# Perceiver layer on 8 cores: one first transfer, centring by VectorE's sum, qk copies ahead of the phases, VectorE rounds all phases

## The chip, the cores and the metric

One Trainium2 chip, all 8 cores, one program. Each core computes two of the 16 batch rows and shares nothing with the others. The metric is the device time in microseconds of the slowest core; lower is better. TensorE is the matmul engine, VectorE (DVE in the profile) and ScalarE (ACT) work on rows of 128 partitions, GpSimd is POOL, SyncE (SP) issues most of the transfers.

## The reference

A perceiver layer on tokens `x` (16 x 32 x 128) with a context of 512 tokens of 96 features. Three residual blocks follow each other:

```python
x = x + xattn(layernorm(x), ctx_768, ...)   # cross attention, FiLM, S4D convolution, FFN
x = x + attn(layernorm(x), ...)             # self attention, quantised to 5 + 10 bits
x = x + ffn(layernorm(x), ...)              # 8 experts, the top 2 of each token
```

The change touches the first block alone. In it, cut to what matters:

```python
Q = (x_text @ Wq).reshape(B, T, 4, 32);  K = (x_vision @ Wk).reshape(B, 512, 4, 32)
scores = einsum('bthd,bghd->bhtg', Q, K) / sqrt(32)       # masked
topv, topi = top_k(scores, 32);  probs = softmax(topv)     # only 32 of 512 stay
c_t = mean over heads of the scattered probs @ (x_vision @ Wv)
# S4D: K[d, l] = 2 Re sum_n dC[d, n] * exp(dtA[d, n] * l), l = 0..31, then a convolution over the tokens
x = layernorm(x_text) * (1 + gate * scale_in) + gate * shift_in ;  y = s4d(x) ...
```

`exp(dtA * l)` has a magnitude exp(l Re(dtA)) and a phase l Im(dtA), which the kernel computes with ScalarE's Exp and Sin tables.

## The kernel before, in words

The kernel is written by hand, engine by engine: each engine has its own block, its instructions run in the order in which they are written, and named semaphores join them. Two batch rows of 32 tokens make 64 tokens on a core; scores have 128 rows (4 heads x 32 tokens) of 512 context tokens for each batch row b.

**Opening.** SyncE issues all loads in one queue (L401 to L417): `query` (the centring matrix and xT), `first` (wq, wkT, head mask), the mask, the two halves of ctxT, and so on to the experts' weights. ScalarE issues `x` and `small`. TensorE multiplies xT by the centring matrix (L748), ScalarE copies the result (xcT, L997), TensorE multiplies by wq (L752), VectorE spreads it over heads (qbd, L480), TensorE multiplies by wkT for both batch rows at once (L755), VectorE copies qk (L487), and TensorE multiplies it by the context, 128x512 scores for each b (L761). Between these products stand fills: products of a constant with itself that nobody reads, `keep_warm(n)` (L724), whose numbers are in `WARM` (L78).

**Phases.** On ScalarE dt = exp(log_dt) (L1000). VectorE multiplies (turns, L483), takes the whole turns off (whole, frac, L484 and L485), and multiplies by the four low powers (kfr, L492); GpSimd multiplies by the six high ones (L1163). The nearest whole number is found by adding and taking away a large constant: `kround`, for the low powers on VectorE (L506), for the high ones in two ScalarE copies (L1022, L1023). GpSimd subtracts (kang, L1166 and L1186), ScalarE takes Sin of it (`turned_angles`, L1013), GpSimd multiplies by the magnitudes (Z), and builds the base Pb (L1188 to L1193) and then ten of the 28 later taps (`terms`); VectorE does the other 18 (L542 to L546) from a copy of Pb that ScalarE puts into PSUM (`s4_base`, L1053).

**Search.** VectorE finds the 32 largest of each row in four rounds: MAX8 finds eight, MATCH_REPLACE8 strikes them (`largest`, `strike`, L496 to L520, alternating between the two b). The counter `search_step` numbers the 16 steps; `found_at` and `struck_at` (L82, L87) say which step is which, and the other engines wait for these numbers. ScalarE writes the exponentials of all scores (L1046), and of the 32 found with their sum (L1052). VectorE multiplies (prob, L530), inverts the sum (rden, L525); ScalarE scales the head mask by it (headsel, L1057); TensorE sums over heads (L801) and on to the FiLM product (L816), which VectorE takes at L557 into xf. The taps end just ahead of that step. Everything behind xf (convolution, FFN, self attention, experts) is not touched.

ScalarE's tables: Exp, Sin, Exp, Gelu, Exp, one load each (`load_table`, L988).

Of the kernel before, what the change touches and what calls it, by code (L numbers as in the profile page):

```python
# [18 lines left out]
ALU = mybir.AluOpType  # L19
# [58 lines left out]
WARM = {"start": 23, "xcT": 10, "q": 12, "qk": 10, "scores": 14}  # L78
# [31 lines left out]
CONST, NCONST = pack({"ident": P, "sel": T, "stacked": TOK, "inverse": 2 * TOK, "halves": 2})  # L110
# [43 lines left out]
def perceiver_layer(nc, ap):  # L154
    with ExitStack() as ctx:
# [23 lines left out]
        ps_base = ps_film  # L179


        query = sb("query", [P, NQUERY])
# [18 lines left out]
        center, xT = (query[:, QUERY[n]] for n in ("center", "xT"))  # L201
        wq, wkT = (first[:, FIRST[n]] for n in ("wq", "wkT"))
        headmask = first[:, FIRST["headmask"]]
        s4 = small[:, SMALL["s4"]].rearrange("p (i n) -> p i n", i=4)
        ident, sel, stacked = (const[:, CONST[n]] for n in ("ident", "sel", "stacked"))
# [10 lines left out]
        ident_tok = const[0:TOK, 0:TOK]  # L216
# [9 lines left out]
        def first_row(name):  # L226
# [18 lines left out]

        qbd = sb("qbd", [P, BC, H, T])
# [104 lines left out]
        whole = sb("whole", [P, NS])  # L351
        frac = sb("frac", [P, NS])
# [23 lines left out]
            "in_query in_first in_x in_small in_ctx0 in_ctx1 in_mask in_tmask in_token in_const in_w in_wlater in_ctxg in_rows in_row0 in_bfilm "  # L376
            "in_wg in_wu in_wd ones_set mask_ready "
            "xcT_ready xcT_sb q_ready qbd_ready qk_ready qk_sb score_ready "
# [18 lines left out]
        def _(sp):  # L397
# [3 lines left out]
            load(query[:], "query", "in_query")  # L401
# [23 lines left out]
        def _(dve):  # L425
# [24 lines left out]

            v.memset(qk[DV:DV + 1].rearrange("p b r -> p (b r)"), 1.0)
# [23 lines left out]

            dve.wait_ge(s["q_ready"], 1)
            dve.wait_ge(s["in_first"], 16)
            q = ps_q[:, D:D + TOK].rearrange("p (b t) -> p b t", b=BC).unsqueeze(2).broadcast_to([P, BC, H, T])
            m = headmask.unsqueeze(1).unsqueeze(3).broadcast_to([P, BC, H, T])
            v.tensor_tensor(qbd[:], q, m, ALU.mult).then_inc(s["qbd_ready"], 1)  # L480
# [5 lines left out]
            dve.wait_ge(s["qk_ready"], 1)  # L486
            v.tensor_copy(qk[0:DV].rearrange("p b r -> p (b r)"), ps_q[0:DV, 256:512]).then_inc(s["qk_sb"], 1)  # L487

# [3 lines left out]
            angles = mark(v.tensor_tensor(kfr[:, low, :], frac[:].unsqueeze(1).broadcast_to([P, BASE, NS]), powers, ALU.mult))  # L492
# [11 lines left out]

            need(angles)
            v.tensor_scalar(kround[:, low, :], kfr[:, low, :], ROUNDER, -ROUNDER, ALU.add, ALU.add).then_inc(s["s4_kround"], 1)  # L506
# [6 lines left out]
            strike(0, 0, ps_score[0][:, :])  # L513
# [797 lines left out]
```

## Time and profile before

| | us |
|---|---|
| time, median of 2 runs | 63.56 (63.48 to 63.63) |
| the profiled execution's own time | 63.44 |
| its span, slowest core (core 1) | 61.6 |
| spans of the 8 cores | 60.9 to 61.6 |
| TensorE busy | 56.6 (92%) |
| VectorE busy | 43.1 (70%) |
| ScalarE busy | 34.7 (56%) |
| GpSimd busy | 25.0 (41%) |

The span runs from the first to the last instruction of the slowest core; what lies around it is launch and end. TensorE's busy time holds hundreds of fills, so its share does not say that it bounds. Starts are in us from the start of the span. When an instruction follows another on its engine without waiting, their times overlap by some 0.06 us.

### The profile page before, as it was taken

How to read it: one execution, taken by the hardware profiler on the slowest of the kernel's cores; microseconds unless marked ns; L12 is line 12 of the kernel's file. 1: busy time of each engine (PE TensorE's matmuls, PEld its weight loads, DVE VectorE, ACT ScalarE, POOL GpSimd, SP SyncE). 2: the span in 40 equal slices, each digit the busy share in tenths (PEclk: the TensorE clock that was granted, in tenths of full speed). 3: DMA queues.
4: the chain of work that ended last, by engine and by line, in shares of the span. 5: the costliest groups of instructions: out<-in, count | busy, mean ns of one | idle time of the engine just before them, and what ended most of it. 6: DMA issues, size and time to landing. Idle time of an engine off the chain costs nothing.

```text
span 61.6 us, 1490 instructions; the slowest of 8 cores (60.9 to 61.6 us)
## 1 busy us (share of the span) xinstructions
PE 56.6 (92%) x525; PEld 41.2 (67%) x525; DVE 43.1 (70%) x176; ACT 34.7 (56%) x116; POOL 25.0 (41%) x39
## 2 busy tenths in 40 slices
PE   5999999998999999999999999999999999897720
PEld 5989748967698999576688776863434735693500
DVE  3246998999999999883676834565699397945320
ACT  0733999999999786779019410243343665552200
POOL 1002894999999998008320370003000012217110
PEclk9999999999999999999999999999999999999996
DMA  0979999899999999899999300000000000000000
GB/s 0 138 124 278 172 186 243 244 314 263 378 348 340 308 367 319 282 362 362 308 340 383 138 21 0 0 0 0 0 0 0 0 0 11 5 0 0 0 0 21
DMA packets 2207, 9.64 MB, mean 156 GB/s; under 512 B 404, under 2 KB 1046, under 8 KB 1816
## 3 DMA queue, kind: packets, MB, share of 16 engines
q1 hardware_dynamic: 1976, 9.37, 50.9%
q10 hardware_dynamic: 224, 0.18, 1.6%
q8 instruction: 4, 0.07, 0.4%
q14 instruction: 3, 0.02, 0.1%
HBM read 9.52 MB, written 0.03 MB: 155 GB/s over the span
## 4 chain that ended last, share of the span: by engine, by line
PE 74%; DVE 15%; issue 3%; ACT 2%; POOL 1%; DVEq 0%
PE ps_film L727 15%; PE ps_score L911 7%; PE ps_q L727 6%; DVE R L503 4%; PE ps L727 4%; PE ps_score L761 3%; PE ps_y L928 3%; DVE top L499 3%; PE ps_score L801 3%; PE ps_film L911 3%; PE ps_q L810 2%; PE ps L857 2%; PE ps_w L781 1%; PE ps_score L935 1%; PE ps L911 1%
## 5 line engine op out<-in xcount | busy, mean ns | idle before, releaser
L727 PE MATMUL ps_film<-const-bfloat16-1.0 128*128 128x128 bf16 x184 | 16.3, 241 | 1.1 <-PEq L1304 0.8
L727 PEld LDWEIGHTS ps_film<-const-bfloat16-1.0 128*128 128x128 bf16 x184 | 13.0, 111 | 4.0 <-issue 1.8
L991 ACT ACT_TABLE_LOAD x5 | 6.4, 1283 | 2.0 <-issue 1.9
L1148 POOL TENSOR_TENSOR rsz<-msz,halfneg 128x1 f32<-128x1 f32 x4 | 2.2, 555 | 11.8 <-ACT junk L1115 11.8
L911 PE MATMUL ps_score<-wg,hT 128*64 128x512 f32 x16 | 4.3, 618 | 0.1
L655 DVE SCALAR_TENSOR_TENSOR sg<-th,ps_score 128x512 f32<-128x512 f32 x4 | 2.7, 687 | 2.4 <-ACT th L1105 2.4
L727 PE MATMUL ps_q<-const-bfloat16-1.0 128*128 128x128 bf16 x63 | 4.4, 221 | 0.0
L727 PEld LDWEIGHTS ps_q<-const-bfloat16-1.0 128*128 128x128 bf16 x63 | 4.0, 103 | 0.2 <-issue 0.2
L1105 ACT ACTIVATE th<-ps_score,rhalf 128x512 f32<-128x512 f32 x4 | 2.7, 684 | 2.4 <-PE ps_score L911 1.4
L503 DVE MATCH_REPLACE8 R<-top,R 128x512 f32<-128x512 f32 x6 | 4.0, 677 | 0.0
L545 DVE SCALAR_TENSOR_TENSOR terms<-Z,ps_film 128x128 f32<-128x128 f32 x18 | 3.9, 277 | 0.0
L499 DVE MAX8 top<-R 128x8 f32<-128x512 f32 x6 | 3.8, 681 | 0.0
L1148 POOL TENSOR_TENSOR rs<-vare,halfneg 64x1 f32<-64x1 f32 x3 | 1.6, 546 | 5.0 <-DVE squared L592 4.0
L1207 POOL TENSOR_TENSOR terms<-Z,Pb 128x512 f32<-128x512 f32 (+1 forms) x4 | 3.4, 864 | 0.2
L1173 POOL TENSOR_TENSOR Z<-cs,mag 128x512 f32<-128x512 f32 (+1 forms) x3 | 3.3, 1090 | 0.0
L1064 ACT ACTIVATE terms<-terms 128x128 f32<-128x128 f32 x10 | 3.0, 299 | 0.1
L1148 POOL TENSOR_TENSOR rhalf<-qms,halfneg 128x1 f32<-128x1 f32 x1 | 0.6, 567 | 5.4 <-DVE qms L646 5.4
L1153 POOL TENSOR_TENSOR ca<-small 128x256 f32<-128x256 f32 x1 | 0.7, 727 | 4.9 <-DMA small<-in_small 4.9
L727 PE MATMUL ps<-const-bfloat16-1.0 128*128 128x128 bf16 x31 | 2.5, 223 | 0.0
L928 PEld LDWEIGHTS ps_y<-wd,prT 128*64 128x64 f32 x32 | 1.8, 137 | 1.0 <-issue 1.0
L928 PE MATMUL ps_y<-wd,prT 128*64 128x128 f32 x32 | 2.1, 275 | 0.2 <-DVE zw L666 0.2
L928 PE MATMUL ps_w<-wd,prT 128*64 128x128 f32 x32 | 2.2, 276 | 0.0
(281 smaller groups left out, 133.6 us busy)
## 6 DMA issues: line engine op xcount, KB each, us to landing
wg<-in_wg SPq DMA_DIRECT2D x1, 2048.0 KB, 16.3
wu<-in_wu SPq DMA_DIRECT2D x1, 2048.0 KB, 21.3
wd<-in_wd SPq DMA_DIRECT2D x1, 2048.0 KB, 26.4
wpack<-in_wpack SPq DMA_DIRECT2D x1, 816.0 KB, 8.3
rows<-in_rows SPq DMA_DIRECT2D x1, 516.0 KB, 11.3
ctxT<-in_ctxT SPq DMA_DIRECT2D x2, 192.0 KB, 5.0
ctxG<-in_ctxG SPq DMA_DIRECT2D x1, 384.0 KB, 8.5
wlater<-in_wlater SPq DMA_DIRECT2D x1, 324.0 KB, 9.6
```

The costliest lines, as they stand in the source:

```text
L499: v.max(top[:, b, r * LANES:(r + 1) * LANES], src).then_inc(s["search_step"], 1)
L503: v.match_replace(R[:, b, :], top[:, b, r * LANES:(r + 1) * LANES], src, TAKEN).then_inc(s["search_step"], 1)
L545: last = v.scalar_tensor_tensor(terms[:, tap, :], Z[:, slot(i)].rearrange("p c n -> p (c n)"), 1.0, ps_base[:, b * 2 * NS:(b + 1) * 2 * NS ...
L655: return mark(v.scalar_tensor_tensor(sg[:, j % 2, :], th[:, j % 2, :], 1.0, ps_gate[j % 2][:, :], ALU.add, ALU.mult))
L727: mm(idle[:, 0:P], unit, unit, start=True, stop=True)
L911: last = mm(ps[j % 2][i * TOK:(i + 1) * TOK, :], hT[:, 0, :], w[:, 2 * j + i, :], start=True, stop=True)
L928: last = mm(ps_z[j % 2][i * TOK:(i + 1) * TOK, 0:D], prT[:, j % 2, c, i * TOK:(i + 1) * TOK], wd[:, 2 * j + i, c, :], start=(c == 0), stop ...
L991: a(nothing[:, n:n + 1], ones[:, 0:1], func)
L1064: a(terms[:, tap, :], terms[:, tap, :], ACT.Copy, accum_out=K[:, tap:tap + 1]).then_inc(s["s4_sums"], 1)
L1148: g.tensor_tensor(dst, src, halfneg[0:dst.shape[0], 0:dst.shape[1]], ALU.pow).then_inc(s[done], 1)
L1173: return g.tensor_tensor(Z[:, part.start + 1:part.stop + 1], cs[:, part], mag[:, part, :].unsqueeze(2).broadcast_to([P, k, 2, NS]), ALU.mult)
L1207: g.tensor_tensor(terms[:, i * BASE + part[0]:i * BASE + part[1], :], z, Pb[:, part[0]:part[1]].rearrange("p b c n -> p b (c n)"), ALU.mul ...
```

## The change

1. `query` is gone as a transfer. xT moves into `first`, the centring matrix into `const`, which lands later. SyncE issues one transfer fewer.
2. Centring: TensorE multiplies xT by a constant matrix of -1/128 (`averages`, set by VectorE), which gives minus the mean, and VectorE adds xT to it (xcT). ScalarE has no part in it.
3. The qk product is split by batch row, into two PSUM banks; VectorE copies the first, ScalarE the second, and ScalarE does so ahead of `dt_`. VectorE's variance steps and mask stand behind qbd.
4. `whole` and `frac` go: the powers multiply `turns` itself. VectorE rounds the high powers too, between the second maximum and the reciprocal, and ScalarE's two copies go.
5. The first round strikes b = 0 before it looks for the largest of b = 1.
6. ScalarE takes the high angles directly behind the low ones, loads Exp, and runs the exponentials of the scores before diag_in and the masks. The copy of the base stands behind the two headsel.
7. GpSimd starts with rs_in and the high product; `ca`, graw come later, and the high kang ahead of graw, Ga and Z.
8. Fewer fills in the opening.

```diff
-WARM = {"start": 23, "xcT": 10, "q": 12, "qk": 10, "scores": 14}
+WARM = {"start": 19, "xcT": 3, "q": 5, "qk": 3, "scores": 14}
...
-QUERY, NQUERY = pack({"center": D, "xT": TOK})
-FIRST, NFIRST = pack({"wq": D, "wkT": DV, "headmask": H})
+FIRST, NFIRST = pack({"xT": TOK, "wq": D, "wkT": DV, "headmask": H})
...
+            v.memset(averages[:], -1.0 / D).then_inc(s["averages_set"], 1)
...
+            dve.wait_ge(s["xcT_ready"], 1)
+            v.tensor_tensor(xcT[:], xT, ps_q[:, 0:TOK], ALU.add).then_inc(s["xcT_sb"], 1)
             dve.wait_ge(s["in_x"], 16)
             step(v.bn_stats(stat[:, 0, :], x[:]))
-            step(v.bn_aggr(mv[:, 0, :], stat[:, 0, :]))
+            known = mark(v.bn_aggr(mv[:, 0, :], stat[:, 0, :]))
+            dve.wait_ge(s["q_ready"], 1)
...
+            v.tensor_tensor(qbd[:], q, m, ALU.mult).then_inc(s["qbd_ready"], 1)
+            need(known)
...
+            dve.wait_ge(s["qk_ready"], 1)
+            v.tensor_copy(qk[0:DV, 0], ps_qk[0][0:DV, 256:256 + P]).then_inc(s["qk0_sb"], 1)
             dve.wait_ge(s["s4_dt"], 1)
-            step(v.tensor_scalar(turns[:], s4[:, 1, :], dt_[:], 1 / (2 * math.pi), ALU.mult, ALU.mult))
-            step(v.tensor_scalar(whole[:], turns[:], ROUNDER, -ROUNDER, ALU.add, ALU.add))
-            v.tensor_tensor(frac[:], turns[:], whole[:], ALU.subtract).then_inc(s["s4_turn"], 1)
+            v.tensor_scalar(turns[:], s4[:, 1, :], dt_[:], 1 / (2 * math.pi), ALU.mult, ALU.mult).then_inc(s["s4_turn"], 1)
...
+            rounded(low)
             dve.wait_ge(s["score_ready"], 1)
             largest(0, 0, ps_score[0][:, :])
+            strike(0, 0, ps_score[0][:, :])
             dve.wait_ge(s["score_ready"], 2)
             largest(1, 0, ps_score[1][:, :])
+            dve.wait_ge(s["s4_kfr"], 1)
+            rounded(slice(BASE, NP_))
...
-            copy(xcT[:], ps_q[:, 0:TOK], "xcT_ready", "xcT_sb")
+            act.wait_ge(s["in_mask"], 16)
+            a(ctxT[DV:DV + 1, 1], mask_u8[DV:DV + 1, 1], ACT.Copy, bias=-MASKED, scale=MASKED).then_inc(s["mask_ready"], 1)
+            copy(qk[0:DV, 1], ps_qk[1][0:DV, 256:256 + P], "qk_ready", "qk1_sb", 2)
...
             turned_angles(0, low)
-            act.wait_ge(s["s4_kfr"], 1)
-            need(mark(a(kround[:, high, :], kfr[:, high, :], ACT.Copy, bias=ROUNDER)))
-            a(kround[:, high, :], kround[:, high, :], ACT.Copy, bias=-ROUNDER).then_inc(s["s4_kround"], 1)
+            turned_angles(1, high)
+            load_table(ACT.Exp)
```

What the engines' programs hold in a row, at the three places where most moves. VectorE from the qk copy into the first round of the search, before and after (kround is the rounding, 256 elements a row for the low powers, 384 for the high ones):

```order
L480 TENSOR_TENSOR qbd<-ps_q,first 128x256
L483 TENSOR_SCALAR turns<-small,dt_ 128x64
L484 TENSOR_SCALAR whole<-turns 128x64
L485 TENSOR_TENSOR frac<-turns,whole 128x64
L487 COPY qk<-ps_q 96x256
L492 TENSOR_TENSOR kfr<-frac,small 128x256
L506 TENSOR_SCALAR kround<-kfr 128x256
L499 MAX top<-ps_score 128x8 x2
L512 RECIPROCAL inv<-inv 128x64
```

```order
L479 COPY qk<-ps_q 96x128
L482 TENSOR_SCALAR turns<-small,dt_ 128x64
L486 TENSOR_TENSOR kfr<-turns,small 128x256
L501 TENSOR_SCALAR kround<-kfr 128x256
L493 MAX top<-ps_score 128x8
L497 MATCH_REPLACE R<-top,ps_score 128x512
L493 MAX top<-ps_score 128x8
L501 TENSOR_SCALAR kround<-kfr 128x384
L513 RECIPROCAL inv<-inv 128x64
L497 MATCH_REPLACE R<-top,ps_score 128x512
```

`whole` and `frac` are gone, one strike stands between the two maxima, and a second rounding ahead of the reciprocal.

ScalarE at the end of the search, before and after (expT gives the sum, ps_film<-Pb is the base for VectorE's taps, headsel the scaled head mask, terms the sums of GpSimd's taps):

```order
L1052 ACTIVATE expT,den<-top,negmax,scale_x 128x32 x2
L973 ACTIVATE ps_film<-Pb 128x512
L1057 ACTIVATE headsel<-selmask,rden 128x32 x2
L1068 ACTIVATE shift<-negmean,rs_in 64x1
L1064 ACTIVATE terms,K<-terms 128x128 x2
```

```order
L1049 ACTIVATE expT,den<-top,negmax,scale_x 128x32 x2
L1053 ACTIVATE headsel<-selmask,rden 128x32 x2
L974 ACTIVATE ps_film<-Pb 128x512
L1065 ACTIVATE shift<-negmean,rs_in 64x1
L1061 ACTIVATE terms,K<-terms 128x128 x2
```

The copy of the base went behind both headsel, whose second waits for VectorE's second reciprocal.

GpSimd from the product for the high powers on, before and after:

```order
L1163 TENSOR_TENSOR kfr<-frac,small 128x384
L1148 TENSOR_TENSOR rs_in<-var_in,halfneg 64x2
L1166 TENSOR_TENSOR kang<-kfr,kround 128x256
L1168 TENSOR_TENSOR Ga<-graw,inv 128x128
L1173 TENSOR_TENSOR Z<-cs,mag 128x512
L1186 TENSOR_TENSOR kang<-kfr,kround 128x384
L1188 TENSOR_TENSOR diff<-Z 128x512
```

```order
L1155 TENSOR_TENSOR kfr<-turns,small 128x384
L1157 TENSOR_TENSOR inv<-aa 128x64
L1159 TENSOR_TENSOR kang<-kfr,kround 128x256
L1160 TENSOR_TENSOR ca<-small 128x256
L1163 TENSOR_TENSOR kang<-kfr,kround 128x384
L1164 TENSOR_TENSOR graw<-ca 128x64
L1165 TENSOR_TENSOR graw<-ca 128x64
L1167 TENSOR_TENSOR Ga<-graw,inv 128x128
L1172 TENSOR_TENSOR Z<-cs,mag 128x512
```

`ca` and graw, which stood ahead of this piece, came into it, rs_in left it for the front, and the high kang stands ahead of Ga and Z.

## Rows read from the trace of the kernel before

**Rows 1.** Chain of waits, core 1, opening: start us, us, what
```profile
3.38 0.68 PE ps_q L748 x2
4.06 1.07 PE ps_film L727 x10
5.12 0.44 PE ps_q L752 x2
5.65 0.43 DVE qbd L480
...
6.55 0.37 DVE whole L484
6.94 0.27 DVE frac L485
...
7.61 2.00 PE ps_score L761 x4
```

**Rows 2.** Timeline of VectorE, core 1: start us, us, line, operation [idle before <- releaser]
```profile
5.99 0.52 DVE L483 TENSOR_SCALAR turns<-small,dt_ 128x64 f32<-128x64 f32 x1
...
7.48 0.41 DVE L492 TENSOR_TENSOR kfr<-frac,small 128x256 f32<-128x256 f32 x1
7.92 0.81 DVE L506 TENSOR_SCALAR kround<-kfr 128x256 f32<-128x256 f32 x1
8.77 0.70 DVE L499 MAX8 top<-ps_score 128x8 f32<-128x512 f32 x1
9.63 0.70 DVE L499 MAX8 top<-ps_score 128x8 f32<-128x512 f32 x1 [0.16 <-PE ps_score L761]
...
11.97 1.28 DVE L499 MAX8 top<-R 128x8 f32<-128x512 f32 x2
...
21.15 0.42 DVE L541 TENSOR_REDUCE K<-ps_film 128x4 f32<-128x256 f32 x1
...
25.72 0.28 DVE L557 TENSOR_TENSOR xf<-xnb,ps_score 64x128 f32<-64x128 f32 x1 [0.16 <-PE ps_score L816]
```

**Rows 3.** Timeline of GpSimd, core 1
```profile
7.49 1.08 POOL L1163 TENSOR_TENSOR kfr<-frac,small 128x384 f32<-128x384 f32 x1
...
12.59 1.00 POOL L1186 TENSOR_TENSOR kang<-kfr,kround 128x384 f32<-128x384 f32 x1
```

**Rows 4.** Timeline of VectorE and GpSimd, core 4
```profile
7.50 0.30 DVE L506 TENSOR_SCALAR kround<-kfr 128x256 f32<-128x256 f32 x1
...
7.61 0.87 POOL L1163 TENSOR_TENSOR kfr<-frac,small 128x384 f32<-128x384 f32 x1
```

**Rows 5.** DMA issues, core 1: tile, queue, KB each, us from issue to landing
```profile
ctxT<-in_ctxT SPq DMA_DIRECT2D x2, 192.0 KB, 5.0
...
first<-in_first SPq DMA_DIRECT2D x1, 114.0 KB, 3.4
query<-in_query SPq DMA_DIRECT2D x1, 96.0 KB, 2.6
```

**Rows 6.** Timeline of ScalarE, core 1
```profile
5.62 0.20 ACT L1000 ACTIVATE dt_<-small 128x1 f32<-128x1 f32 x1 [1.30 <-DMA small<-in_small]
...
12.07 0.15 ACT L1025 ACTIVATE negscale_x<-ps_q 128x2 f32<-128x2 f32 x1
...
12.84 0.40 ACT L1035 ACTIVATE diag_in<-const,small 128x128 f32<-128x128 f32 x1
...
13.80 0.51 ACT L1015 ACTIVATE fold<-kang 128x384 f32<-128x384 f32 x1
...
18.98 0.19 ACT L1052 ACTIVATION_READ_ACCUMULATOR expT<-top,negmax,scale_x 128x1 f32 x1
...
19.47 0.58 ACT L973 ACTIVATE ps_film<-Pb 128x512 f32<-128x512 f32 x1
...
20.54 0.33 ACT L1057 ACTIVATE headsel<-selmask,rden 128x32 f32<-128x32 f32 x1 [0.24 <-DVE rden L525]
```

**Rows 7.** Timeline of TensorE, core 1, fills ahead of the scores
```profile
6.75 0.75 PE L727 MATMUL ps_film<-const-bfloat16-1.0 128*128 128x128 bf16 x10
```

More of the change, by code:

```diff
@@ L179, in perceiver_layer @@
         ps_base = ps_film
-        query = sb("query", [P, NQUERY])
+        ps_qk = [ps_q, ps_w]
         first = sb("first", [P, NFIRST])
@@ L199, in perceiver_layer @@
         wd = sb("wd", [P, E, FC, D])
-        center, xT = (query[:, QUERY[n]] for n in ("center", "xT"))
-        wq, wkT = (first[:, FIRST[n]] for n in ("wq", "wkT"))
-        headmask = first[:, FIRST["headmask"]]
+        xT, wq, wkT, headmask = (first[:, FIRST[n]] for n in ("xT", "wq", "wkT", "headmask"))
         s4 = small[:, SMALL["s4"]].rearrange("p (i n) -> p i n", i=4)
-        ident, sel, stacked = (const[:, CONST[n]] for n in ("ident", "sel", "stacked"))
+        center, ident, sel, stacked = (const[:, CONST[n]] for n in ("center", "ident", "sel", "stacked"))
         inverse = const[:, CONST["inverse"]].rearrange("p (i t) -> p i t", i=2)
@@ L350, in perceiver_layer @@
         turns = sb("turns", [P, NS])
-        whole = sb("whole", [P, NS])
-        frac = sb("frac", [P, NS])
         kfr = sb("kfr", [P, NP_, NS])
@@ L491, in _ @@
             dve.wait_ge(s["s4_turn"], 1)
-            angles = mark(v.tensor_tensor(kfr[:, low, :], frac[:].unsqueeze(1).broadcast_to([P, BASE, NS]), powers, ALU.mult))
+            angles = mark(v.tensor_tensor(kfr[:, low, :], turns[:].unsqueeze(1).broadcast_to([P, BASE, NS]), powers, ALU.mult))
             def largest(b, r, src):
@@ L754, in _ @@
             pe.wait_ge(s["qbd_ready"], 1)
-            mm(ps_q[0:DV, 256:512], wkT, qbd[:].rearrange("p b h t -> p (b h t)"), start=True, stop=True).then_inc(s["qk_ready"], 1)
+            for b in range(BC):
+                mm(ps_qk[b][0:DV, 256:256 + P], wkT, qbd[:, b].rearrange("p h t -> p (h t)"), start=True, stop=True).then_inc(s["qk_ready"], 1)
             keep_warm(WARM["qk"])
-            pe.wait_ge(s["qk_sb"], 1)
             pe.wait_ge(s["mask_ready"], 2)
             for b in range(BC):
+                pe.wait_ge(s[f"qk{b}_sb"], 1)
                 pe.wait_ge(s[f"in_ctx{b}"], 16)
@@ L1033, in _ @@
                 a(negmax[:, b:b + 1], top[:, b, 0:1], ACT.Copy, scale=negscale_x[:, b:b + 1]).then_inc(s["negmax_ready"], 1)
+            act.wait_ge(s["negmax_ready"], BC)
+            for b in range(BC):
+                act.wait_ge(s["search_step"], struck_at(b, 0))
+                a(ps_score[b][:, :], ps_score[b][:, :], ACT.Exp, bias=negmax[:, b:b + 1], scale=scale_x[:, b:b + 1]).then_inc(s["exp_ready"], 1)
             act.wait_ge(s["in_const"], 16)
@@ L1039, in _ @@
                 a(selmask[:, b, :], sel, ACT.Copy, scale=tmask[:, b:b + 1]).then_inc(s["selmask_ready"], 1)
-            turned_angles(1, high)
-            load_table(ACT.Exp)
-            act.wait_ge(s["negmax_ready"], BC)
-            for b in range(BC):
-                act.wait_ge(s["search_step"], struck_at(b, 0))
-                a(ps_score[b][:, :], ps_score[b][:, :], ACT.Exp, bias=negmax[:, b:b + 1], scale=scale_x[:, b:b + 1]).then_inc(s["exp_ready"], 1)
             copy(bias[:], ps_w[:, 3 * D:3 * D + HC], "bias_ready", "bias_sb")
@@ L1057, in _ @@
                 a(headsel[:, b, :], selmask[:, b, :], ACT.Copy, scale=rden[:, b:b + 1]).then_inc(s["headsel_ready"], 1)
+            copy(ps_base[:, :], Pb[:].rearrange("p b c n -> p (b c n)"), "s4_P", "s4_base")
             def sum_terms(n, some=range(BASE), ready=None):
@@ L1184, in _ @@
             powers_of_z(0, slice(0, BASE)).then_inc(s["s4_Z"], 1)
-            pool.wait_ge(s["s4_kround"], 2)
-            g.tensor_tensor(kang[:, high, :], kfr[:, high, :], kround[:, high, :], ALU.subtract).then_inc(s["s4_kang"], 1)
             pool.wait_ge(s["s4_Z"], 1)
@@ L1279, in layouts @@
     }
-    first = packed(FIRST, {"wq": f["xattn_Wq"], "wkT": f["xattn_Wk"].T, **k})
     cores = []
@@ L1287, in layouts @@
             **shared,
-            "query": packed(QUERY, {"xT": x.T, **k}),
-            "first": first,
+            "first": packed(FIRST, {"xT": x.T, "wq": f["xattn_Wq"], "wkT": f["xattn_Wk"].T, **k}),
             "x": x,
```

60 lines of the change are left out of this document (27 added, 33 removed).

## The prediction

> **What bounds the kernel now.** I read the chain of waits first. Over the opening 26 us it passes from the centring product on TensorE to the q product, VectorE's query block, the phase steps, the qk copy and the scores [rows 1]. The reader is to see that ten fill products stand *in* that chain: 1.07 us between the centring product and the q product, although ScalarE's copy of xcT needs only part of it. The timeline of VectorE comes second [rows 2]. From the first maximum at 8.77 us to the last tap it is an unbroken row: one wait of 0.16 us at 9.63, and one of 0.16 us at 25.72 where the FiLM product is late. So whatever is won before 8.77 counts only if it moves the first maximum, and every instruction put into the search is paid in full. What stands before 8.77 is not the score product alone: it ran from 7.61 and its first half was there at about 8.6, while `kround` ended at 8.73. The first maximum was released by the rounding, not by the scores.
>
> **Why the rounding was late.** It took 0.81 us for 256 elements [rows 2]. In those microseconds GpSimd ran its product for the high powers, 7.49 to 8.57 [rows 3]. On core 4 the same rounding took 0.30 us; there the product came behind it, entered at 7.61 when the rounding had begun at 7.50 [rows 4]. I read this as 0.5 us of standing still. In the same way `turns` took 0.52 us for 64 elements, where a quarter of the rounding's data should take about 0.2. The Trainium skill has the rule for this ("SBUF — State Buffer", Who interferes with whom): a VectorE instruction in a two-port mode and a GpSimd instruction exclude each other for a whole instruction. The traces of core 1 and core 4 agree, 0.81 against 0.30 us. The rule speaks against this change, which gives VectorE a second large rounding; without it the sum below would be 63.1 us.
>
> **The change, part by part,** on core 1, the slowest.
> Transfers: the centring matrix leaves the first transfer. That becomes xT, wq, wkT and the head mask, 32 + 114 = 146 KB in one, where 96 KB landed by about 3.35 us and the next 114 KB by about 4.56 [rows 1, 5]. Bounds for its landing: 3.35 (size costs nothing) and, in proportion, 3.35 + 50/114 x 1.2 = 3.9. I take 3.6, nearer to the 96 KB row as only half of that transfer's size is added. Everything behind it on SyncE's queue is issued about 0.45 us earlier. ctxT had 5.0 us from issue to landing [rows 5], so its halves come at about 6.7 and 7.0 us, some 0.4 earlier, and cost nothing: see the rivals.
> Opening chain: product 0.68 (3.6 to 4.3) [rows 1]; VectorE's sum of 128x64 about 0.25 with its semaphores (4.6), in the place of ScalarE's copy; q product 0.65 to 0.7 at the slow pace, its weight load included (5.3), since only three fills stand before it; query block 0.43 (5.75) [rows 1]; qk for the first batch about 0.5, for the second 0.25 more (6.3 and 6.55). The three small variance steps and the mask, some 0.6 us of VectorE, now run under these products. qk copies of 128 columns: about 0.3 on VectorE (6.65), by `kfr`'s 0.41 for 256 [rows 2], and as much on ScalarE (6.85). Scores can begin at 6.7 instead of 7.61: 0.9 us earlier, first half there at 7.7.
> Phases: `dt_` used to run at 5.62 as soon as `small` had landed [rows 6]; now it stands behind ScalarE's qk copy, at 6.85 to 7.05. `turns`, with GpSimd idle, 0.2 (7.3). `whole` and `frac` (0.37 and 0.27 us) are gone [rows 1]. `kfr` 0.41 (7.75). Then the low rounding: GpSimd's high product is released by the same `turns`, is held by `kfr`, and then holds the rounding. Before, the rounding ended 0.84 us after `kfr` ended (7.89 to 8.73) [rows 2, 3]; nothing in the change alters that pair, so 8.55 to 8.6. Bounds: 0.30 (no stall, rows 4) and 0.84. I take the upper, it is the same pair of instructions in the same order. So 0.9 us of earlier scores become 0.15 us of earlier first maximum.
> Search: before, from the end of the low rounding to the first maximum of round two 3.24 us (8.73 to 11.97), 0.2 of it waiting for the second score. Now that wait is gone, the first strike waits about 0.1 for its own maximum, and the high rounding comes in: 384 elements, 0.36 us by rows 4, 0.3 to 0.4 on the engine if GpSimd is quiet. Sum 3.24 - 0.2 + 0.1 + 0.35 = 3.45 to 3.5. Is GpSimd quiet? From 8.6 it has the sum of squares, a third of a microsecond, and the low difference and `ca`, 256 elements each, at some 0.7 by `kang`'s 1.00 for 384 [rows 3]; so it is done at about 10.3, and the high rounding comes at 10.65. Unstalled by 0.3 us; stalled it would cost up to 0.7. Round two then begins at 8.57 + 3.45 = 12.0 us, against 11.97: nothing won.
> GpSimd: `kang` high (1.00 us) [rows 3] now ahead of Ga and Z, after the high rounding (11.0 to 12.0), with graw behind it. Diff begins some 0.6 us later than before, and the base Pb, the pool terms and the high Z with it. These have room: Pb is wanted at 19.5 at the earliest.
> ScalarE: its two high roundings go, the exponentials come ahead of diag_in and the masks (12.84 to 13.80, 0.96 us) [rows 6]. It waits for `kang` high until 12.05, then has what stood from 13.80 to 19.17 (5.37), the scales, Gb and negmax (12.07 to 12.84, 0.77) and the masks: 7.1 us, the first sum `den` at 19.15. VectorE asks for it at about 19.65. Covered by 0.5 us.
> End of the search: the copy of the base to PSUM (0.58) stood at 19.47, ready long before VectorE's reduction at 21.15. It now stands behind the second headsel, which is released by VectorE and starts at 20.54 for 0.33 us [rows 6]. So base is there at 20.57 + 0.3 + 0.6 = 21.5, and the reduction waits 0.3 us. That is a new stall on the bounding engine. In return the first headsel no longer stands behind that copy, and the u chain starts earlier; so the 0.16 us that VectorE waited at 25.72 is no longer needed, and of the 0.3 only about 0.15 arrives at xf.
> Sum: 12.0 - 11.97 = +0.05, base wait +0.3, slack used -0.16: +0.2 us. All behind xf is the same code. The profiled execution took 63.44 us (span 61.6 and 1.8 around it), 63.44 + 0.2 = **63.6 us**; the two timed runs have their median 0.12 us above that execution, well inside what I can claim.
>
> **Rivals.**
> The opening carries through: first data at 3.4 and the low rounding free of GpSimd, as on core 4. Then -0.2 and -0.5 against the forecast: 62.9 us. For it: core 4's 0.30 us [rows 4]. Against it: there GpSimd's sum of squares came late and held its product back; now that product has nothing in front of it.
> TensorE stays at the slow pace (the slower side). The page grants 2.4 GHz in every slice but the last, yet ten fills took 1.07 us in the opening and 0.75 at 6.75 us [rows 1, 7], 0.11 and about 0.06 from one to the next, as at 1.2 and 2.4 GHz; the change cuts the opening fills from 55 to 30 and lets the engine stand from about 2.9 us (19 fills of 0.11 after 0.8) to 3.6. If it is still slow when the scores start, their 2.00 us become nearly 4: first half at 8.6 (free), second at 10.5 where VectorE wants it at 10.0: +0.5 us, so 64.1 us, and with the high rounding then pushed under a GpSimd instruction (+0.5) 64.6. It decides from 6.7 us on; it needs the slow pace 0.5 us longer than core 1 had it.
> ScalarE becomes the bound: kang high more than 0.5 us later than I put it makes `den` late, VectorE stands, about +0.3: 63.9 us.
> The change doesn't bring the scores forward, because ctxT lands when it did (7.1 and 7.45). Then the first half is there at 8.1, still before the rounding: no price, 63.6 us.
>
> **How the numbers follow.** Forecast 0.55 (with the ctxT case in it), its own range 63.2 to 64.0; opening carries through 0.25; slow pace 0.12; ScalarE 0.08. Range 62.8 to 64.3: it holds the first rival's value and half of the slow-pace case. Two per cent, about what a measurement of this kernel can tell from no change, are 62.3 and 64.8 us. Faster than that needs both bounds of the opening and no wait at the base, 0.03; slower needs slow scores and a stalled rounding, 0.04; within 0.93.
>
> **What would show it.** Right: scores begin near 6.7 us, the low rounding lasts about 0.8 us and ends with GpSimd's product, the first maximum follows it at once, round two begins within 0.3 us of 12.0, the reduction of the base waits 0.3 us for ScalarE. Wrong: a low rounding of 0.3 us (the gain of the opening is real), a wait before the second maximum (slow scores), a high rounding over 0.5 us, or a wait of VectorE at the first reciprocal.

## The result, and the profile after

The changed kernel takes 66.93 us, median of 11 runs (65.25 to 67.85), beside 63.92 us of the kernel before on the same chip (10 runs, 63.48 to 65.36): ratio 1.0297, 95% interval 1.0218 to 1.0376. It is slower, where 63.6 us in a range of 62.8 to 64.3 had been forecast. The profiled execution took 66.87 us. The ratios compare undisturbed runs alone, of this kernel the four of 65.25 to 65.95 us, and give a loss of 1.9 us; its other runs, the profiled one among them, took 66.7 to 67.9 us, so the medians lie 3.0 us apart.

Spans and mean granted clock of the cores after:

```profile
core 0: 62.2 us, clock 0.992
...
core 3: 63.8 us, clock 0.977
core 4: 63.4 us, clock 0.998
core 5: 61.9 us, clock 0.983
...
core 7: 64.9 us, clock 0.976
```

The cores were within 0.7 us of each other before; now they lie 3 us apart. So the loss is not a term that each core pays alike. Two kinds of core stand out, 7 and 3.

**Core 7, the slowest: TensorE at half pace.** The chain of waits after, core 7 (start us, us, what):

```profile
0.73 2.48 DMA first<-in_first
...
3.25 0.69 PE ps_q L749 x2
...
5.47 0.73 PE ps_q L756 x2
6.20 0.43 PE ps_w L756 x2
...
7.01 3.75 PE ps_score L762 x4
10.77 2.13 PE ps_film L727 x20
...
13.84 4.51 PE ps_film L727 x48
18.35 0.28 PE ps_w L777 x2
...
19.61 0.89 PE ps_w L782 x8
```

The first transfer lands at 3.21 us. The score products take 3.75 us where they took 2.00 [rows 1], and the 20 fills behind them 2.13 us, 0.107 each, which is the pace of the opening fills (1.07 for ten, [rows 1]) and not that of 6.75 us (0.75 for ten, [rows 7]). In the fills behind L769 it lasts on. The windows of core 7, fills alone (stretch, us, TensorE busy and fills, granted clock, DMA share, GB/s; a fill that reaches over the edge of a stretch is counted in it):

```profile
10.80:12.80 2.00, 2.00 (x20) 1.00 0.94 258
13.80:14.80 1.00, 1.00 (x10) 1.00 1.20 369
...
17.80:18.40 0.60, 0.55 (x10) 1.00 1.04 355
```

Up to 17.4 us the fills start 0.107 us apart, from there on 0.058 us. The 1.00 in the granted clock's column does not contradict this. The trace has no clock record for this core before 17.3 us, where one of 2.4 GHz begins, and the views print a stretch without a record as the full clock. On the eight cores that first record begins between 8.4 and 17.3 us; in the kernel before it began between 3.8 and 5.9 us. Where there is no record, the distance from one fill to the next shows the pace. The chain of the kernel before, core 1, at the same two products:

```profile
15.14 0.28 PE ps_w L775 x2
...
16.39 0.89 PE ps_w L781 x8
```

They now stand 3.2 us later. VectorE, core 7, after:

```profile
7.65 0.43 DVE L486 TENSOR_TENSOR kfr<-turns,small 128x256 f32<-128x256 f32 x1
8.11 0.80 DVE L501 TENSOR_SCALAR kround<-kfr 128x256 f32<-128x256 f32 x1
9.10 0.70 DVE L493 MAX8 top<-ps_score 128x8 f32<-128x512 f32 x1 [0.18 <-PE ps_score L762]
...
10.80 0.70 DVE L493 MAX8 top<-ps_score 128x8 f32<-128x512 f32 x1 [0.21 <-PE ps_score L762]
11.42 0.34 DVE L501 TENSOR_SCALAR kround<-kfr 128x384 f32<-128x384 f32 x1
...
12.75 1.28 DVE L493 MAX8 top<-R 128x8 f32<-128x512 f32 x2
...
21.77 0.16 DVE L525 RECIPROCAL rden<-den 128x1 f32<-128x1 f32 x1 [1.28 <-ACT expT L1049]
...
28.83 0.28 DVE L557 TENSOR_TENSOR xf<-xnb,ps_score 64x128 f32<-64x128 f32 x1 [0.87 <-PE ps_score L817]
```

Read it beside [rows 2]: round two begins at 12.75 against 11.97 (+0.78). From there to `prob` (19.81, before 19.03) nothing is added. From `prob` to the first reciprocal it is 1.96 against 0.60 us (+1.36), from there to the reduction 1.76 against 1.52 (+0.24), and from the reduction to xf 5.30 against 4.57 (+0.73). The sum is 3.11 us, and xf is 28.83 - 25.72 = 3.11 us later. The largest term is a wait for ScalarE, and ScalarE's timeline says whom it waits for itself, before on core 1 and after on core 7:

```profile
17.98 0.15 ACT L973 ACTIVATE bias<-ps_w 128x4 f32<-128x4 f32 x1
```

```profile
20.53 0.17 ACT L974 ACTIVATE bias<-ps_w 128x4 f32<-128x4 f32 x1 [1.46 <-PE ps_w L782]
20.60 0.27 ACT L974 ACTIVATE winc<-ps_w 128x128 f32<-128x128 f32 x1
20.76 0.60 ACT L974 ACTIVATE film<-ps 96x512 f32<-96x512 f32 x1
21.24 0.41 ACT L1049 ACTIVATE expT<-top,negmax,scale_x 128x32 f32<-128x32 f32 x1
...
22.69 0.32 ACT L1053 ACTIVATE headsel<-selmask,rden 128x32 f32<-128x32 f32 x1 [0.34 <-DVE rden L525]
```

Three copies of weight products stand ahead of the sums in ScalarE's order. Before, the last of these products ended at 17.28 us and the copies began at 17.98 us without a wait; with TensorE 3.2 us late they hold the sums. A product that nobody wanted soon became the bound through the order of another engine.

Cores 1, 3, 4 and 6 ran their scores at 3.75 us too, but their clock record begins at 11.9 to 13.5 us, and VectorE did not wait at the first reciprocal there. Why core 7 stayed slow until 17.3 us is not shown by any run.

**Core 3: `small` lands late.** ScalarE, core 3:

```profile
6.69 0.27 ACT L974 ACTIVATE qk<-ps_w 96x128 f32<-96x128 f32 x1 [2.63 <-PE ps_w L756]
8.34 0.20 ACT L1003 ACTIVATE dt_<-small 128x1 f32<-128x1 f32 x1 [1.38 <-DMA small<-in_small]
```

VectorE, core 3:

```profile
8.58 0.25 DVE L482 TENSOR_SCALAR turns<-small,dt_ 128x64 f32<-128x64 f32 x1 [2.02 <-ACT dt_ L1003]
...
10.25 0.70 DVE L493 MAX8 top<-ps_score 128x8 f32<-128x512 f32 x1
```

And the DMA issues of core 3 (KB, median us from issue to landing):

```profile
ctxT<-in_ctxT SPq DMA_DIRECT2D x2, 192.0 KB, 6.7
...
first<-in_first SPq DMA_DIRECT2D x1, 146.0 KB, 2.5
small<-in_small ACTq DMA_DIRECT2D x1, 139.0 KB, 7.0
```

`small` carries log_dt, from which the phases start. In the kernel before it took 3.2 to 4.3 us from issue to landing on the eight cores; now it takes 4.3 to 7.0, and on core 3 the first maximum moves to 10.25 us. ScalarE issues it at the same 1.31 us in both kernels. On this core ctxT was late as well, its first half landed at 8.04 us:

```profile
8.17 3.75 PE L762 MATMUL ps_score<-ctxT,qk 97*128 97x512 f32 x4 [1.20 <-DMA ctxT<-in_ctxT]
```

The low rounding ended at 10.13 us and the first half of the slow scores came 0.1 us after it, so here the two held the first maximum nearly equally.

### The profile page after: what moved, and what is told of

The parts are those of the page before. It is cut to its first block, busy times and chain, and to the rows that moved or that the text cites. A ratio compares the mean times of both kernels' runs of the same rounds, so it can differ in the third digit from the quotient of the medians.

```text
span 64.9 us, 1445 instructions; the slowest of 8 cores (61.9 to 64.9 us)
## 1 busy us (share of the span) xinstructions
PE 60.0 (92%) x502; PEld 43.3 (67%) x502; DVE 43.1 (66%) x177; ACT 33.8 (52%) x114; POOL 25.1 (39%) x39
## 4 chain that ended last, share of the span: by engine, by line
PE 82%; DMA 4%; DVE 4%; issue 3%; ACT 2%; POOL 1%; DVEq 0%
PE ps_film L727 20%; PE ps_score L912 6%; PE ps_q L727 6%; PE ps_score L762 6%; DMA first<-in_first 4%; PE ps L727 3%; PE ps_y L929 3%; PE ps_score L802 3%; PE ps_film L912 3%; PE ps_q L811 2%; PE ps L858 2%; PE ps_q L769 1%; PE ps_w L782 1%; PE ps_score L936 1%; PE ps L912 1%
## 5 line engine op out<-in xcount | busy, mean ns | idle before, releaser
L727 PEld LDWEIGHTS ps_film<-const-bfloat16-1.0 128*128 128x128 bf16 x159 | 13.7, 127 | 3.6 <-issue 2.5
L762 PE MATMUL ps_score<-ctxT,qk 97*128 97x512 f32 x4 | 3.8, 1094 | 0.1
L1145 POOL TENSOR_TENSOR rs_in<-var_in,halfneg 64x2 f32<-64x2 f32 x1 | 0.9, 921 | 4.8 <-DVE var_in L474 4.8
```

Of the source, the lines that this page charges most:

```text
L727: mm(idle[:, 0:P], unit, unit, start=True, stop=True)
L762: mm(ps_score[b][:, :], qk[:, b, :], ctxT[:, b, :], start=True, stop=True).then_inc(s["score_ready"], 1)
L1145: g.tensor_tensor(dst, src, halfneg[0:dst.shape[0], 0:dst.shape[1]], ALU.pow).then_inc(s[done], 1)
```

## The experiments

The experiments were measured in five groups; those of one group share a chip and the runs of the kernel before. The medians of that kernel in these groups were 64.6, 64.7, 64.7, 63.8 and 65.3 us, so ratios are compared across groups, and medians only within one.

### The fills

**e1_fills_back:** the changed kernel with the fills of before.

```diff
-WARM = {"start": 19, "xcT": 3, "q": 5, "qk": 3, "scores": 14}
+WARM = {"start": 23, "xcT": 10, "q": 12, "qk": 10, "scores": 14}
```

> The changed kernel with the opening fills of the kernel before (23, 10, 12, 10 in place of 19, 3, 5, 3). Theory A (the fills that went let TensorE keep its slow pace until 9 to 17 us, and the in-order fills and products behind make ScalarE's bias copy and the first sum late): scores at full pace, x4 in about 2.0 us instead of 3.75, no wait of VectorE at the first reciprocal; the time comes back to 63.6 to 64.4 us on the slowest core. Rival B (the new order of the engines is what costs, fills do not matter): 66 us or more, as the changed kernel.

65.61 us, ratio 1.0199 (1.0085 to 1.0313): slower than before, and not as fast as the 63.6 to 64.4 us expected. TensorE, core 3:

```profile
5.07 0.87 PE L727 MATMUL ps_film<-const-bfloat16-1.0 128*128 128x128 bf16 x12
...
6.85 2.10 PE L762 MATMUL ps_score<-ctxT,qk 97*128 97x512 f32 x4
```

On every core the scores took 1.93 to 2.35 us, and VectorE waited at the first reciprocal on one core alone, 0.26 us on core 1, whose `small` was the latest. On that core the clock record falls to 1.2 GHz from 10.4 to 17.3 us, after TensorE had stood 2.3 us, until 8.7 us, waiting for `ctxT`. So the wait of core 7 goes with the pace. By the ratios two thirds of the loss are still there, though the two intervals overlap, and `small` took 5.0 to 7.5 us in this run too. VectorE's first maximum followed the low rounding without a wait on all eight cores.

**e2_before_few_fills:** the opposite edit on the kernel before, the fills 19, 3, 5 and 3.

> The kernel before with the few opening fills of the changed one (19, 3, 5, 3). Theory A: scores at half pace on most cores and a slowest core of 65 to 67 us. Rival B: the chain of the opening gets shorter by some 0.7 us of fills and the time is 63 to 63.9 us.

67.23 us, ratio 1.0451 (1.0261 to 1.0640). TensorE, then VectorE, core 1:

```profile
7.91 3.75 PE L761 MATMUL ps_score<-ctxT,qk 97*128 97x512 f32 x4 [1.19 <-DMA ctxT<-in_ctxT]
```

```profile
9.99 0.70 DVE L499 MAX8 top<-ps_score 128x8 f32<-128x512 f32 x1 [1.21 <-PE ps_score L761]
11.70 0.70 DVE L499 MAX8 top<-ps_score 128x8 f32<-128x512 f32 x1 [1.01 <-PE ps_score L761]
```

All eight cores show 3.75 to 3.78 us. One line of four numbers, on an otherwise untouched kernel, costs 4.5%, with a wide interval. Core 2 repeats core 7's path: its fills keep 0.107 us until 17.2 us, VectorE waits 0.71 us at the first reciprocal and 1.13 us at xf. Before, these fills stood in the chain and looked like 1 us to win.

**e3_start_26** and **e4_chain_fills** ask which fills count: 26 instead of 19 at the start with few behind, or 19 at the start with the 10, 12 and 10 of before.

```diff
-WARM = {"start": 19, "xcT": 3, "q": 5, "qk": 3, "scores": 14}
+WARM = {"start": 26, "xcT": 3, "q": 5, "qk": 3, "scores": 14}
```

> The changed kernel with 26 fills at the start instead of 19, so that TensorE has no pause ahead of the first product; the fills inside the chain stay few. If the pause of 0.2 to 0.4 us at 3 us is what keeps the pace slow: as e1, 63.5 to 64.3. If the dense fills between the small products are what it needs: still slow, 65 to 67 us.

66.62 us, ratio 1.0297 (1.0147 to 1.0447): scores of 2.60 to 3.75 us on six cores, 1.95 and 2.11 us on two. Closing the pause ahead of the first product is not enough.

```diff
-WARM = {"start": 19, "xcT": 3, "q": 5, "qk": 3, "scores": 14}
+WARM = {"start": 19, "xcT": 10, "q": 12, "qk": 10, "scores": 14}
```

> The changed kernel with 19 fills at the start and the old 10, 12 and 10 inside the chain: the mirror of e3. If the fills in the chain decide: about 64 us, with the q product later by some 0.7 us. If the pause at 3 us decides: 65 to 67 us.

65.68 us, ratio 1.0245 (1.0140 to 1.0350), scores at 1.93 or 1.94 us on seven cores. The fills between the products bring the pace, but the expected 64 us were missed, and the intervals of the two kernels overlap. On three cores `dt_` starts when `small` lands, as late as 8.23 us. On the five others it starts 0.5 to 1.7 us behind `small`, held by the qk copy, since many of the fills now in the chain still run at the slow pace.

**e14_before_between:** the kernel before, ten fills fewer in two gaps.

```diff
-WARM = {"start": 23, "xcT": 10, "q": 12, "qk": 10, "scores": 14}
+WARM = {"start": 23, "xcT": 5, "q": 12, "qk": 5, "scores": 14}
```

> The kernel before with 5 instead of 10 fills behind the centring product and 5 instead of 10 behind the qk product; 23 and 12 stay. If the number of fills in the chain only delays it, q begins 0.5 us earlier and scores about 0.5 to 0.8 us, but the first maximum waits for the rounding: 0 to 0.2 us faster than before. If the pace of TensorE hangs on these ten fills too, scores last 3 us or more on some cores and the kernel is 1 to 2.5 us slower.

64.77 us, ratio 1.0163 (1.0120 to 1.0205): slower, by the second theory, though less marked than it said. Five cores kept their pace. TensorE on core 5, one of three that did not:

```profile
5.11 0.66 PE L752 MATMUL ps_q<-xcT,first 128*128 128x64 f32 x2 [0.55 <-DMA first<-in_first]
5.56 1.49 PE L727 MATMUL ps_film<-const-bfloat16-1.0 128*128 128x128 bf16 x12
...
8.46 2.45 PE L761 MATMUL ps_score<-ctxT,qk 97*128 97x512 f32 x4
```

On cores 3 and 5 TensorE stood 0.73 and 0.55 us ahead of the q product, for `first`, and its scores took 2.52 and 2.45 us. The ten fills of [rows 1] were the cover of that wait. On core 6 it was `small` that came late, 6.6 us after its issue; the scores began at 9.93 us and took 3.18.

### The transfer

**e5_small_early:** e1, with `small` issued by SyncE directly behind `first`, in place of ScalarE.

```diff
             load(first[:], "first", "in_first")
+            load(small[:], "small", "in_small")
...
-            act.dma_start(small[:], ap["small"]).then_inc(s["in_small"], 16)
```

> The changed kernel with the old fills (as e1_fills_back) and the transfer small issued by SyncE directly behind first instead of by ScalarE. Theory A2 (with one transfer fewer in front, the two ctxT halves are issued so early that small, issued at the same time as before on the other queue, lands 1 to 3 us later, at up to 8.8 us; on those cores the phase chain starts late): small lands by about 5 us on every core, the end of the low rounding is then set by ScalarE's order alone, 8.4 to 9.0 on all cores, and the slowest core is at 64.0 to 64.8 us against 65.6. Rival (small's landing is covered by the qk copy that stands ahead of dt): same time as e1 within 0.3 us.

64.60 us, ratio 1.0069 (1.0017 to 1.0120). The DMA issue on core 3:

```profile
small<-in_small SPq DMA_DIRECT2D x1, 139.0 KB, 2.3
```

2.3 to 2.6 us on every core, and the spans are within 1.1 us of each other again (61.4 to 62.5). The edit also sets the halves of ctxT back to 2.0 us, where the kernel before issued them; e16 moves them without `small`.

**e9_small_before_x:** e1, with ScalarE issuing `small` ahead of `x`.

> The changed kernel with the old fills (as e1_fills_back), small still issued by ScalarE, but ahead of x: at 0.74 instead of 1.32 us. Theory A2 (what counts is how long small is issued ahead of the ctxT halves: 0.8 us before the change, 0.3 in it): with 0.9 us ahead small lands within 3.5 to 4.5 us of its issue on every core as before, and the time is 64.3 to 64.9 us. Rival (ScalarE's queue itself is served late once SyncE's queue is full, whatever the order): small still takes 5 to 7 us, 65.2 to 65.8 us.

66.42 us (66.16 to 66.63), beside 64.72 of before in the same group; there is no interval. `small` came 2.9 to 4.1 us after its issue, near what was expected, but the 64.3 to 64.9 us were missed: `first` needed 2.6 to 3.8 us, landing as late as 4.52, and the low rounding ended at 9.0 to 11.05. A place in front is paid by what stood there.

**e13_small_only:** the changed kernel with its few fills, and the edit of e5 alone.

> The changed kernel with its few fills, and small issued by SyncE right behind first. If the late small and the slow TensorE are two separate costs that add, this gives back about 1.0 us of the 3 (as small did with the fills back: 65.6 to 64.6), so some 65.6 to 66.0 us beside about 64.0 of before, with low rounding ended by 9.5 us on every core while scores still last 3.0 to 3.8 us on several. If the slow scores hide the late small, the gain is under 0.4 us: 66.5 us or more.

64.77 us, ratio 1.0159 (1.0107 to 1.0211), beside 63.79 of before. The low rounding ended at 7.8 to 8.8 us everywhere; the scores took 3.10 to 3.75 us on five cores. It is faster than the 65.6 to 66.0 us expected, so an early `small` gives back more than was thought. By the ratios the two costs add: see the square below.

**e16_ctx_held** asks why `small` was late. It is e1 with one wait on SyncE ahead of the two halves of ctxT.

```diff
+            sp.wait_ge(s["ones_set"], 1)
             sp.dma_start(ctxT[0:DV, 0], ap["ctxT"][:, 0]).then_inc(s["in_ctx0"], 16)
```

> The changed kernel with all fills back, and SyncE holds the two halves of ctxT until VectorE has set its constants, so they are issued at about 2.35 us instead of 1.6, some 1.0 us behind small (0.3 in the changed kernel, 0.8 in the kernel before). If small is late because the halves follow it too closely, it lands 3.2 to 4.5 us after its issue on every core, the low rounding ends by 9.3 us, and the time is 64.6 to 65.0 us. If small is late for another reason (the larger first, const's size, the load of the whole chip), it still takes 5 us and more on several cores and the time stays at 65.6 us or, with ctxT later, above.

SyncE's queue and the DMA issues, core 3:

```profile
2.31 0.32 SPq L400 DMA_DIRECT2D ctxT<-in_ctxT  x1
2.68 0.42 SPq L401 DMA_DIRECT2D ctxT<-in_ctxT  x1
```

```profile
ctxT<-in_ctxT SPq DMA_DIRECT2D x2, 192.0 KB, 4.9
small<-in_small ACTq DMA_DIRECT2D x1, 139.0 KB, 3.9
```

`small` took 3.9 to 4.4 us on all eight cores. The one edit was the moment from which these two, and what SyncE issues behind them, may go. On core 3 it was 2.31 us in place of 1.60. ctxT itself came hardly later: its halves were issued around 2.5 us and needed 4.0 to 4.9 us (the median over the cores 4.65), against 1.8 and 4.5 to 7.3 us (median 5.5) in e1, so 7.2 against 7.3 us. The time, 65.39 us (64.49 to 69.32) beside 65.25 (63.84 to 65.53), has no interval and was not settled. On core 5 the scores ran in 1.93 us, yet the clock record falls to 1.2 GHz from 18.8 to 25.6 us, behind a wait of 2.58 us for `wpack`; the copies came late by the same path, and VectorE waited 2.62 us at the first reciprocal. The wait of core 7 thus needs a slow TensorE near 17 to 20 us, and slow scores are not the only way to it.

**e17_before_ctx_early** is the reverse on the kernel before: the small transfer of the mask goes behind the two halves of ctxT, so that these are issued at 1.62 us, as in the changed kernel.

```diff
-            load(mask_u8[DV:DV + 1], "mask", "in_mask")
             sp.dma_start(ctxT[0:DV, 0], ap["ctxT"][:, 0]).then_inc(s["in_ctx0"], 16)
             sp.dma_start(ctxT[0:DV, 1], ap["ctxT"][:, 1]).then_inc(s["in_ctx1"], 16)
+            load(mask_u8[DV:DV + 1], "mask", "in_mask")
```

> The kernel before with the transfer of the mask behind the two halves of ctxT, which are then issued at about 1.6 and 2.0 us, as in the changed kernel. If their nearness to small's issue (1.32) makes it late, small takes 5 us and more on several cores, dt_ comes at 6.3 us or later there, and the kernel is 0.5 to 1.5 us slower. If that is not the cause, small lands 3.2 to 4.3 us after its issue as before and the time is within 0.3 us of before.

70.80 us (68.21 to 71.15), beside 65.25: no interval, but no run of it is near one of before. ScalarE on core 4, and VectorE on core 3:

```profile
8.74 0.20 ACT L1000 ACTIVATE dt_<-small 128x1 f32<-128x1 f32 x1 [4.43 <-DMA small<-in_small]
```

```profile
8.40 0.42 DVE L474 TENSOR_SCALAR ctxT<-mask_u 1x512 f32<-1x512 uint8 x1 [4.02 <-DMA mask_u<-in_mask]
```

`small` took 4.6 to 7.4 us, 5.6 and more on six cores. With the transfers as they were before (its own trace, e2, e12 and e14) it took 3.2 to 5.2 us on 30 of 32 cores, and 6.6 and 7.7 on the two others. The price was far above the 1.5 us expected, because a second thing moved: the mask, 1 KB, now landed at 8.4 us on core 3, and in this kernel it stands ahead of the query block on VectorE. The waits let TensorE stand, and on three cores it ran the scores in 3.7 to 3.8 us on top. As a proof of the direction the run is good, as a measure of the price it is not.

### The other moved steps

**e6_dt_first:** e1, with dt_ and the squares ahead of ScalarE's qk copy again.

```diff
-            copy(qk[0:DV, 1], ps_qk[1][0:DV, 256:256 + P], "qk_ready", "qk1_sb", 2)
...
             a(aa[:], s4[:, 0:2, :], ACT.Square).then_inc(s["s4_squares"], 1)
+            copy(qk[0:DV, 1], ps_qk[1][0:DV, 256:256 + P], "qk_ready", "qk1_sb", 2)
```

> The changed kernel with the old fills and ScalarE's dt_ and squares ahead of its qk copy, small issued as in the change. If the place of dt_ is what costs: the low rounding ends 0.5 to 0.8 us earlier on cores where small lands in time, time 64.8 to 65.2. If small's landing rules the slowest core: 65.6 us as e1, and the qk copy (and scores) late with it.

65.70 us, ratio 1.0261 (1.0195 to 1.0327): nothing, since `small` took 5.0 to 7.3 us. An instruction moved ahead of its data gains nothing.

**e7_small_dt_base:** e1 with `small` early, dt_ first, and the copy of the base ahead of the headsel.

> Both edits, and the copy of the base back ahead of the two headsel. Theory A2 with the terms of the record: low rounding ends by 8.0 to 8.3 (unless GpSimd stalls it more), no wait of VectorE at the reduction of the base: 63.3 to 63.8 us, at or a little under the kernel before. If the base copy was moved for a reason (Pb comes late in this order), VectorE waits at the reduction or ScalarE at the copy and the time is 64 us or more.

64.19 us, ratio 1.0004 (0.9964 to 1.0045): as fast as before. The reduction does not wait. But xf waits 0.40 to 0.43 us on every core for L818, where it waited 0.14 us at most in e5: the stall of the base has moved, not gone. From round two to xf it is 13.95 to 13.97 us in e5 and 14.03 to 14.05 here, so what e7 gains on e5 comes from the place of `dt_`.

**e10_base_between:** e7, with the base copy between the two headsel.

> e7 with the copy of the base between the two headsel instead of ahead of both. Theory: neither wait of e5 (0.16 us at the reduction, 0.25 us later than before) nor that of e7 (0.42 us at xf for the FiLM product) remains; from the first maximum of round two to xf 13.6 to 13.7 us instead of 14.0; 0.2 to 0.4 us faster than e7, 63.6 to 64.0 us. If Pb is late even there, the reduction still waits and nothing is won.

64.30 us (63.75 to 64.44), no interval. The reduction does not wait, xf still waits 0.35 us; the expected end of both waits did not come, and from round two to xf it is 13.95 to 13.97 us again, as in e5.

**e8_pool_behind** tests the stall of the rounding: e7, with GpSimd's high product held until VectorE's low rounding is over.

```diff
+            pool.wait_ge(s["s4_kround"], 1)
             g.tensor_tensor(kfr[:, high, :], turns[:].unsqueeze(1).broadcast_to([P, NP_ - BASE, NS]), powers, ALU.mult).then_inc(s["s4_kfr"], 1)
```

> e7 with GpSimd's product for the high powers held until VectorE's low rounding is done. If the 0.8 us of the low rounding are a stall behind that product: the rounding takes 0.3 us and ends 0.5 us earlier, the first maximum then waits for the scores instead, 0.1 to 0.4 us faster than e7; GpSimd's chain starts about 0.4 us later. If 0.8 us are its own time: no change of its length, 0.3 us slower than e7.

64.28 us, ratio 1.0048 (1.0001 to 1.0096). VectorE, core 3:

```profile
7.81 0.29 DVE L502 TENSOR_SCALAR kround<-kfr 128x256 f32<-128x256 f32 x1
8.34 0.70 DVE L494 MAX8 top<-ps_score 128x8 f32<-128x512 f32 x1 [0.24 <-PE ps_score L763]
```

The same 256 elements take 0.29 to 0.30 us on all eight cores, and 0.80 or 0.81 on every core of every other variant of the changed kernel. The 0.5 us are won, and 0.24 to 0.36 of them go at once to a wait for the scores; the product, now later, stalls the high rounding, 0.48 to 0.60 us in place of 0.34. No gain reaches the end.

**e12_before_pool_behind:** the same wait in the kernel before.

> The kernel before with GpSimd's high product held until VectorE's low rounding is done. The rounding takes 0.3 instead of 0.8 us; the first maximum comes at most 0.1 to 0.4 us earlier, since the first scores are there then, and the second maximum still waits for its scores: same time within 0.2 us of before.

65.63 us (64.53 to 68.79), beside 64.72 (63.71 to 67.16). The rounding again took 0.29 us, and the maximum waited for the scores. On the time this run is inconclusive; a gain it does not show.

**e11_fewer_between** and **e15_e11_again:** e10 with 23, 5, 12 and 5 fills, the version that looked best.

> e10 with 5 instead of 10 fills behind the centring product and behind the qk products (23, 5, 12, 5). If 50 fills are enough to bring the pace up on all cores: opening 0.3 to 0.5 us shorter, 63.3 to 63.7 us. If the pace needs them: some cores at half pace in the scores, slowest core 64.5 us or more.

64.00 us (63.71 to 69.44), beside 64.72. Measured again, with more runs:

> The kernel of e11 again (all fills but ten of the two gaps, small early, dt_ first, base copy between the headsels), with more rounds, since one of its runs was disturbed. If e11's 64.0 us holds, it is 0.3 to 0.7 us faster than before (ratio 0.990 to 0.996); if it was chance, it is within 0.2 us of before, as e7 and e10 were.

63.81 us beside 63.79, ratio 1.0039 (0.9998 to 1.0080). The spans are 60.7 to 61.7 us, those of before. e11's lead was chance; no version here beats the kernel before. Unlike in e14, taking out the ten fills costs nothing: TensorE stands at the q product for 0.02 us at most, with one transfer fewer to wait for.

## Why the prediction was wrong

The square of the two causes, as ratios to before:

| | `small` by ScalarE | `small` early, by SyncE |
|---|---|---|
| few fills | 1.0297 (the change) | 1.0159 (e13) |
| fills of before | 1.0199 (e1) | 1.0069 (e5) |

`small` is worth 0.013 to 0.014 in both rows, some 0.85 us; the fills 0.009 to 0.010 in both columns, some 0.6 us. Of neighbouring cells only the change and e13 have intervals that do not overlap, and barely (1.0218 and 1.0211), so both sizes are rough; what supports the causes is what the traces show changing, and for the fills e2. e5 to e7 is another 0.0065, 0.4 us, for the place of `dt_`, and e7 stands at parity. Together this is the 1.9 us of the ratio. That a typical run lost 3.0 us is not taken apart: the profiled one did by core 7's wait.

**The step that failed** is "Everything behind it on SyncE's queue is issued about 0.45 us earlier ... and cost nothing". The landing of ctxT was weighed, but `small` was taken to land as before because neither its issue nor its size was touched. It shares the DMA engines with what SyncE issues. Before, ctxT was issued 0.7 to 0.8 us behind it, now 0.2 to 0.3, and it landed up to 3.1 us later: over 5.2 us after its issue on 32 of the 40 cores of the five traces with that order (the change, e1, e3, e4, e6). e16 shows that by moving the issues of ctxT and what follows them, and e17, which moves the mask too, shows it the other way round. Nor did ctxT land 0.4 us earlier: its first half came at 5.2 to 8.0 us, where 6.7 had been taken and where before it was 5.3 to 7.2. The Trainium skill ("DMA: Bandwidth & Descriptors", Queues, rings and completion order) says that a DMA engine alternates packet by packet between the queues that have work for it, and that a transfer's completion is written only behind that engine's earlier writes of all queues. The trace agrees with the direction: on core 3 `small` landed at 1.3 + 7.0 = 8.3 us and ctxT's median half at 8.5, where on core 1 before it was 5.6 and 7.2. Which of the two rules makes it, no run here tells apart.

**The slow-pace rival** was right in its mechanism and wrong in its chance (0.12) and size (64.1 to 64.6 us). Its sum ended at the second maximum. The forecast itself took the full pace for the scores, and that is the second step that failed: 3.75 us in place of 2.00 on five cores. The 2.4 GHz that the page prints for the opening, which the prediction set against its slow fills, was a stretch without a record. The runs showed a pace that stays down behind the scores (the windows above: until 17.4 us), and a second place where it arrives: the bias product, ScalarE's copies, the first sum. The prediction had named a wait at the first reciprocal as a sign against itself, but only by way of a late `kang`; the sign came by TensorE. e2 has the price of the mechanism, 4.5% (interval 2.6 to 6.4), on a kernel that shares nothing else with the change.

**The opening chain** was too short. From the landing of `first` to the end of the low rounding 4.95 us had been forecast (3.6 to 8.55); core 7 took 5.7 (3.21 to 8.91) and core 0, where `small` was not last, 5.55. The transfer itself was overestimated: 146 KB landed at 3.1 to 3.3 us, as 96 KB did before on core 1 (3.33); size cost nothing, the lower bound. But the qk products took 0.73 and 0.43 us at the slow pace in place of 0.5 and 0.25, and `dt_` behind the qk copy, which waits for the second of them, passes that on. The place of `dt_` behind that copy is worth 0.4 us (e7 against e5).

**Right were** the stall of the low rounding (0.80 us after, 0.29 in e8, so the cause named in the prediction is shown) and the high rounding (0.34 us for the 0.35 forecast). The search met its forecast of 3.45 to 3.5 us on core 0 (8.87 to 12.37, 3.50 us) by luck: slow scores held both maxima back there. In e1, without them, it took 3.25 or 3.26 us on every core, so the term was 0.2 us too large. The base copy made the reduction wait, by 0.15 to 0.16 us where 0.3 had been taken, and round two to xf, 13.75 us before on core 1, took 13.96 in e5, 0.2 us more for the 0.15 forecast. But the exchange for the first headsel was worth nothing either way (e5 against e7 and e10: the wait goes from the reduction to xf).

**The rival of an opening that carries through** had its cause tested in e8: the free rounding exists, but behind it wait the scores, which the prediction had named as the second thing that releases the first maximum.

## What to carry to other kernels

A transfer that is not touched by a change can be moved by it: list for every early load what else is in flight in the microseconds around it, on all queues, and when each neighbour is issued. Before taking out fills that stand in the chain, read the spacing of fills in the rows, and ask what the next large product and the last small one cost at double length, and which engine copies them in order ahead of something urgent. When one core carries the time, compare the cores first: two different causes sat on two different cores here, and the page of the slowest showed only one.

## What the runs showed of the hardware

The views' granted clock was 0.97 to 1.0 on cores whose fills and products ran at half pace for 10 us or more, because it counts a stretch without a record as the full clock; the spacing of identical fills (0.107 against 0.055 to 0.06 us) tells the pace there, and changes when the first record of 2.4 GHz begins. Between 3.2 and 6.9 us after the start TensorE of the changed kernel was busy nearly without a gap, with three, five and three fills between its fp32 products, and stayed slow on all eight cores; with ten, twelve and ten the record of 2.4 GHz began at 3.6 to 6.7 us (e1) and 6.5 to 9.4 us (e4). Seven to eight tenths of a microsecond in the issue of two transfers of 192 KB moved the landing of a third one on another engine's queue by 0.9 to 3.4 us (e1 against e16), and behind the same two transfers a load of 1 KB took 5.8 us (e17, core 3). And the spread was large: with the old fills and `small` exposed the cores lay 3.4 us apart (e1), with it early 1.1 (e5).
